# Split products for queries, keys and values, and a reordered attention loop, in a one-core block of state-space mixer, sliding-window attention and quantised feed-forward

## The chip, the cores and the metric

One Trainium2 chip, one core of it. The metric is the device time of one execution in microseconds. The core has five engines that run their own instruction streams and meet through semaphores: PE (TensorE, matrix products), DVE (VectorE), ACT (ScalarE), POOL (GpSimd) and SP, which issues DMAs. PE takes its operands from SBUF and writes PSUM, here one tensor `bank` of eight banks of 512 fp32 columns.

## The reference

`x` has 8 batches of 128 tokens of width 256. The reference computes, in order:

```
h  = x @ W.T + scaled low-rank adapter of the batch
x1 = x + layernorm(scan mixer(h) * silu(z)) @ W_out.T        # 32 heads of 64, state 64
q, k, v = x1 @ Wq.T, x1 @ Wk.T, x1 @ Wv.T                    # 8 query heads, 4 key/value heads of 32
q, k = rms norm, then rotary positions;  new k, v are written to a paged cache
o  = softmax(mask(q k^T / 16)) v over the last 128 positions;  a = o @ Wo.T
out = x1 + bitlinear(gelu(bitlinear(a, w1)), w2)             # rows to 8 bits, weights to -1, 0, 1
```

Queries, keys and values have to keep nearly fp32 precision, because the scores and the 8-bit rounding behind them amplify an error.

## The kernel before, in words

The work has three stages. The mixer (0 to 300 us of the span) runs eight groups of heads in a loop; the change doesn't touch it. It forms its products from operands split in a high part (type F32R) and a low part: high by high, high by low and low by high, three single passes that add in PSUM.

The projection stage (300 to about 376 us) goes batch by batch. PE's order for batch n is `project(n, 0, 10)`, `square_sum(n)`, `turned(n-1)` (two transposes of the finished row tile `x1`), `project(n, 10, 16)` and `qkv(n-1)`. `normed(n)` on DVE (lines 1041 to 1060) makes `x1` from the projection, with one square root by ACT in the middle (`deviation`). ACT copies the transposed rows from bank 6 to `x1T`, and `qkv` multiplies them by `wqkv`, both fp32. The first four batches (n below `QL` = 4) get queries, keys and values, 512 columns, the last four keys and values alone, 256; their queries come later, in `query_rows(4..7)`. `squares`, `qk_norm`, the products on POOL (line 576) and `rotate_keys` finish a key, and SP writes it to a scratch in HBM (line 405). ACT and DVE quantise the feed-forward weights in the same time (`weights_squared`, lines 763 to 774).

Between the stages the new keys and values come back: POOL's `written(b)` (line 593) gathers the rows of the cache window by indirect DMA, two for each batch. DVE and ACT norm the queries of the last four batches (`query_norm`, `query_squares`), two before this round trip and two after it, and POOL rotates them (`query_products`, line 582) between its gathers.

The attention loop runs iteration n on every engine at once, and the engines' orders are written out by hand. On PE (lines 1663 to 1683): `scores(n+1)`, `probabilities(n, 0, 2)` (transposes of exponentials through banks 5 and 6), `ffn_input(n-2)` (transposes of quantised rows through bank 7), `keys(n+2)`, `attention_out(n-1)`, `probabilities(n, 2, 4)`, `hidden(n-2)` into banks 3 and 4, `rounded(n-3)` (transposes of the quantised hidden rows, as fp16, through bank 6), `weighted(n)` into bank 7 and `ffn_output(n-3)` into bank 0. `scores` use banks 1 to 4. On ACT (lines 810 to 843): copies of the probabilities, the quantised rows (line 818), keys (796), the attention output (826), Gelu of the hidden rows (833), the rounded hidden rows from fp16 to bf16 with the magic number taken off (840), and eight exponentials (787); a table is loaded before Gelu and again before the exponentials. On DVE (lines 1278 to 1311): reciprocal and product for the attention output `oT` (1285, 1289), the output rows (1296), `masked(n+1)` (a mask of 128 by 256 from a threshold, line 1225, then eight maxima, line 1233), `low_keys(n+2)`, and `quantised` twice, for the attention output and for the hidden rows (lines 1257 to 1267).

A wait that shapes the loop: `ffn_input(n-2)` waits for the `oT` of iteration n, since both use bank 7, and `weighted(n)` waits for ACT's copy of the attention output for the same reason.

Of the kernel before, what the change touches and what calls it, by code (L numbers as in the profile page):

```python
# [16 lines left out]
F32 = mybir.dt.float32  # L17
# [8 lines left out]
P = 128  # L26
# [69 lines left out]
def build(nc, d, out):  # L96
    ctx = ExitStack()
    with ctx:
# [102 lines left out]
        s_wout, s_x1, s_x1t, s_x1e = sems("wout x1 x1t x1e")  # L201
# [75 lines left out]
        x1T = sb("x1T", [P, B, KD, P])  # L277
        wqkv = sb("wqkv", [P, KD, 512])
# [17 lines left out]
        w2_in = sb("w2_in", [P, FFT * DM])  # L296

        maskb = y_flat[:, 11264:11776].rearrange("p (s n) -> p s n", s=2)
# [30 lines left out]
        w1 = kv_new[:].rearrange("p b n -> p (b n)")  # L329
        w2 = w2_in[:]  # L330
        wr = nwt[:]

# [23 lines left out]
        def _(sp):  # L356
# [38 lines left out]
            sp.dma_start(wqkv[:], d["wqkv"]).then_inc(s_wqkv, 16)  # L395
# [17 lines left out]
        def _(pool):  # L413
# [191 lines left out]
            for n in range(B):  # L605
                written(n)
                if n == 0:
                    query_products(QL)
                    query_products(QL + 1)
                if n in (1, 2):  # L610
                    query_products(QL + 1 + n)

        @block.scalar
        def _(act):
# [111 lines left out]
            def query_squares(m):  # L726

                s = m % 2
                act.wait_ge(s_q, m - QL + 1)
                if m >= QL + 2:  # L730
                    act.wait_ge(s_qmsq, m - QL - 1)
                nc.scalar.activation(sq[:, s, 0:QW], bank[:, m, 0:QW], ACT.Square).then_inc(s_qsq, 1)
                act.wait_ge(s_qmsq, m - QL + 1)
                nc.scalar.activation(rms[:, s, 0:AH], msq[:, s, 0:AH], ACT.Sqrt).then_inc(s_qrms, 1)

            def weights_squared(a):
# [5 lines left out]
                nc.scalar.activation(wr[:, a, :], w, ACT.Square, accum_out=wss[:, a:a + 1]).then_inc(s_wss, 1)  # L742

            act.wait_ge(s_ang, 1)
            nc.scalar.activation(trig[:].rearrange("p a b i -> p (a b i)"), rc.rearrange("p a b i -> p (a b i)"),
                                 ACT.Sin).then_inc(s_sin, 1)
            for n in range(B):
# [4 lines left out]
                nc.scalar.copy(x1T[:, n, :, :].rearrange("p k n -> p (k n)"), bank[:, 6, 0:DM]).then_inc(s_x1e, 1)  # L752
# [23 lines left out]
            for m in range(QL, B - 1):  # L776
                query_squares(m)
# [29 lines left out]
            query_squares(B - 1)  # L807
            keys_out(1)
            exps(0)
            for n in range(B + 3):  # L810
# [16 lines left out]
                if n < B:  # L827
                    probabilities_out(n, 2, 4)
                if 0 <= n - 2 < B:
# [922 lines left out]
```

## Time and profile before

| | us |
|---|---|
| median of three runs | 510.06 (509.46 to 511.65) |
| profiled execution, whole | 505.31 |
| its span | 503.5 |
| PE busy | 450.6 (89%) |
| DVE busy | 346.4 (69%) |
| ACT busy | 247.5 (49%) |
| POOL busy | 133.8 (27%) |

The profile shows one execution; its times count from the start of the span. A busy share is a mean over stages with different bounds, so it says little about one stage: the windows, the chain of waits and the timeline do. PE's busy time includes products whose ends are modelled.

### The profile page before, as it was taken

To read this page: it belongs to the slowest core of one execution; us is meant where nothing else is said; L and a number is where in the kernel's file an instruction comes from. 1 tells how busy PE (TensorE), PEld (TensorE's weight loads), DVE (VectorE), ACT (ScalarE), POOL (GpSimd) and SP (SyncE) were. 2 spreads that over 40 slices of the span, in tenths; PEclk is the share of its full clock that TensorE was granted. 3 is DMA by queue.
4 is the path that set the end of the run, shared out by engine and by line. 5 is a ranking of instruction groups with operands and counts; after the bars stand their busy time and mean duration, and the time that the engine had idled before them with its cause. 6 is when DMAs were issued, how large, how long until landed. Compare 5 with 4: busy or idle time off the path is not lost.

```text
span 503.5 us, 9661 instructions
## 1 busy us (share of the span) xinstructions
PE 450.6 (89%) x3522; PEld 364.4 (72%) x3522; DVE 346.4 (69%) x690; ACT 247.5 (49%) x459; POOL 133.8 (27%) x146
## 2 busy tenths in 40 slices
PE   6899999999999999999999999999982787776754
PEld 2379889889788798898897988788871554444533
DVE  0677795977948959769589476444556797777453
ACT  1253445435544544446355252322441989998732
POOL 1674522504204114023031003534127630000000
PEclk9999999999999999999999999999995799999778
DMA  7456324424432334223331009011011110000000
GB/s 260 190 112 234 82 93 83 126 79 74 120 89 70 110 83 102 81 81 110 96 70 42 1 1 336 12 53 33 10 33 33 42 36 1 12 10 12 12 11 31
DMA packets 26906, 38.63 MB, mean 77 GB/s; under 512 B 2869, under 2 KB 22841, under 8 KB 26496
## 3 DMA queue, kind: packets, MB, share of 16 engines
q1 hardware_dynamic: 25472, 35.98, 24.6%
q0 software_dynamic: 1408, 2.33, 1.7%
q8 instruction: 14, 0.23, 0.2%
q14 instruction: 12, 0.10, 0.1%
HBM read 36.96 MB, written 2.23 MB: 78 GB/s over the span
## 4 chain that ended last, share of the span: by engine, by line
PE 74%; ACT 10%; DVE 6%; issue 4%; DMA 3%; SPq 1%; POOL 1%; ACTq 0%; DVEq 0%; POOLq 0%
PE bank L1458 11%; PE bank L1377 7%; PE bank L1357 6%; PE bank L1425 6%; PE bank L1359 6%; PE bank L1360 6%; PE bank L1392 4%; PE bank L1406 3%; PE bank L1405 3%; PE bank L1404 3%; PE bank L1393 3%; PE bank L1394 3%; PE bank L1416 3%; ACT nwt L787 2%; DMA woutT<-in_woutT 2%
## 5 line engine op out<-in xcount | busy, mean ns | idle before, releaser
L944 DVE TENSOR_TENSOR_SCAN dec<-dec,con 128x1024 f32<-128x1024 f32 x32 | 76.1, 2379 | 2.8 <-DMA dec<-dec_scratch 2.8
L633 ACT COPY bcT<-bank 128x512 f32<-128x512 f32 x64 | 37.4, 586 | 49.5 <-PE bank L1360 49.5
L1458 PE MATMUL bank<-woutT,y_T 128*128 128x257 f32 x256 | 58.0, 380 | 0.0
L670 ACT ACTIVATE sz<-bank 128x512 f32<-128x512 f32 x32 | 19.1, 598 | 73.9 <-PE bank L1394 70.5
L970 DVE TENSOR_TENSOR gT<-bank,dec 128x512 f32<-128x512 f32 x64 | 40.8, 679 | 21.1 <-PE bank L1377 20.9
L1458 PEld LDWEIGHTS bank<-woutT,y_T 128*128 128x128 f32 x256 | 48.0, 190 | 8.1 <-issue 1.9
L1357 PE MATMUL bank<-h0hi,wbc_hi 128*128 128x512 f32 x128 | 52.4, 410 | 0.6 <-ACT bcT L633 0.6
L1359 PE MATMUL bank<-h0lo,wbc_hi 128*128 128x512 f32 x128 | 50.0, 391 | 0.0
L1360 PE MATMUL bank<-h0hi,wbc_lo 128*128 128x512 f32 x128 | 49.9, 390 | 0.0
L982 DVE TENSOR_TENSOR ysum<-bank,xd 128x512 f32<-128x512 f32 x32 | 22.1, 689 | 33.8 <-PE bank L1425 23.9
L534 POOL TENSOR_SCALAR woutT<-woutT,gam 128x256 f32<-128x256 f32 x16 | 14.8, 924 | 103.7 <-PE bank L1425 103.7
L1392 PE MATMUL bank<-h0hi,wxz_hi 128*128 128x256 f32 x128 | 39.5, 308 | 0.0
L1377 PE MATMUL bank<-bcT 64*128 64x128 f32 x512 | 37.2, 285 | 0.0
L1405 PE MATMUL bank<-wxz_lo,h0hi 128*128 128x256 f32 x128 | 36.2, 283 | 0.0
L1404 PE MATMUL bank<-wxz_hi,h0hi 128*128 128x256 f32 x128 | 36.2, 283 | 0.0
L1406 PE MATMUL bank<-wxz_hi,h0lo 128*128 128x256 f32 x128 | 36.2, 283 | 0.0
L1394 PE MATMUL bank<-h0hi,wxz_lo 128*128 128x256 f32 x128 | 36.1, 282 | 0.0
L1393 PE MATMUL bank<-h0lo,wxz_hi 128*128 128x256 f32 x128 | 36.1, 282 | 0.0
L1377 PEld LDWEIGHTS bank<-bcT 64*128 64x128 f32 x512 | 31.1, 187 | 6.6 <-issue 5.6
L1425 PE MATMUL bank<-gT,x_sb 128*64 128x128 f32 x512 | 35.0, 279 | 0.1
L1425 PEld LDWEIGHTS bank<-gT,x_sb 128*64 128x64 f32 x512 | 27.3, 136 | 5.5 <-issue 5.0
L1357 PEld LDWEIGHTS bank<-h0hi,wbc_hi 128*128 128x128 f32 x128 | 24.0, 187 | 10.1 <-ACT bcT L633 3.3
(242 smaller groups left out, 1019.0 us busy)
## 6 DMA issues: line engine op xcount, KB each, us to landing
dec<-dec_scratch SPq DMA_DIRECT2D x32, 512.0 KB, 5.2
wbc<-in_wbc SPq DMA_DIRECT2D x8, 512.0 KB, 6.0
wxz<-in_wxz SPq DMA_DIRECT2D x8, 512.0 KB, 3.5
woutT<-in_woutT SPq DMA_DIRECT2D x1, 2080.0 KB, 11.4
x<-in_x SPq DMA_DIRECT2D x2, 512.0 KB, 4.9
kv_new<-in_w SPq DMA_DIRECT2D x1, 1024.0 KB, 7.8
w_in<-in_w SPq DMA_DIRECT2D x1, 1024.0 KB, 10.0
newkv_scratch<-kvrow SPq DMA_DIRECT2D x8, 128.0 KB, 1.7
```

The source lines that it names most:

```text
L944: nc.vector.tensor_tensor_scan(of, of, eye, 0.0, ALU.mult, ALU.add).then_inc(s_scan, 1)
L1357: nc.tensor.matmul(bank[:, u % 2, :], wbc_hi[:, k, ms], h0hi[:, k, sl], start=k == 0, stop=False)
L1359: nc.tensor.matmul(bank[:, u % 2, :], wbc_hi[:, k, ms], h0lo[:, k, sl], start=False, stop=False)
L1360: last = nc.tensor.matmul(bank[:, u % 2, :], wbc_lo[:, k, ms], h0hi[:, k, sl], start=False, stop=k == KD - 1)
L1377: last = nc.tensor.matmul(bank[:, 2 + 2 * s + e, b * PT + i * T:b * PT + (i + 1) * T], bcT[rows, i, ts], bcT[rows, 2 + i, ts], start=True, ...
L1392: nc.tensor.matmul(to, wxz_hi[:, k, zs], h0hi[:, k, pair], start=k == 0, stop=False)
L1393: nc.tensor.matmul(to, wxz_hi[:, k, zs], h0lo[:, k, pair], start=False, stop=False)
L1404: nc.tensor.matmul(to, h0hi[:, k, ts], wxz_hi[:, k, 0:GW], start=k == 0, stop=False)
L1405: nc.tensor.matmul(to, h0hi[:, k, ts], wxz_lo[:, k, 0:GW], start=False, stop=False)
L1406: last = nc.tensor.matmul(to, h0lo[:, k, ts], wxz_hi[:, k, 0:GW], start=False, stop=k == KD - 1)
L1425: last = nc.tensor.matmul(bank[e * HP:(e + 1) * HP, 6, i * PT + b * T:i * PT + (b + 1) * T], x_sb[:, s, b * GW + h * HP:b * GW + (h + 1) * ...
L1458: last = nc.tensor.matmul(bank[:, 4 + n % 2, 0:DM + 1], y_T[:, c, n * T:(n + 1) * T], woutT[:, c, 0:DM + 1], start=c == 0, stop=c == FT - 1)
```

## The change

- `qkv` and `query_rows` use rows and weights in high and low parts (F32R) in three passes. ACT copies the high part of the transposed rows to `x1h`, DVE subtracts it from bank 6 to get `x1l` (`low_rows`). The weights land in the last rows of `q_all` and are split once, by ACT and DVE, ahead of the first `normed`. Rows of the first four batches keep two places in turn, those of the last four one each.
- The feed-forward weights land in the two halves of `nwt` and are rounded in place; their squares are dumped in `kv_new`. `w2_in` goes.
- The query norms of the last four batches are split in sums, roots and scaling and interleaved ahead of the gathers; two scalings come after the first mask. POOL gathers two batches before the first query products.
- All eight masks are made once, as bf16, before the loop; `masked` no longer makes one. `low_keys(1)` stands inside the first mask, and the rotations of the last three batches' queries inside the first two iterations.
- `hidden` writes banks 5 and 6, the rounded rows are transposed through bank 4. PE's order is now `probabilities(n, 2, 4)` before `keys(n+2)`, and `weighted(n)` before `rounded(n-3)`. ACT copies all probabilities before the keys.
- The rounded hidden rows are taken from PSUM by DVE (a subtraction of the magic number) instead of ACT, between the two quantisations.

```
 # placement
-        x1T = sb("x1T", [P, B, KD, P])
-        wqkv = sb("wqkv", [P, KD, 512])
+        x1h = sb("x1h", [P, 2 + B - QL, KD, P], F32R)
+        x1l = sb("x1l", [P, 2 + B - QL, KD, P], F32R)
+        wqkv_hi = sb("wqkv_hi", [P, KD, 512], F32R)
+        wqkv_lo = sb("wqkv_lo", [P, KD, 512], F32R)
-        maskb = y_flat[:, 11264:11776].rearrange("p (s n) -> p s n", s=2)
+        maskb = y_flat[:, 11264:12288].bitcast(BF16).rearrange("p (b n) -> p b n", b=B)
-        w1 = kv_new[:].rearrange("p b n -> p (b n)")
-        w2 = w2_in[:]
         wr = nwt[:]
+        w1, w2 = wr[:, 0, :], wr[:, 1, :]
+        wsqd = kv_new[:].rearrange("p b n -> p (b n)")
+        wqkv = q_all[:, B - 4:B, :].rearrange("p a n -> p (a n)").rearrange("p (k n) -> p k n", k=KD)
...
 # GpSimd
             for n in range(B):
                 written(n)
-                if n == 0:
+                if n == 1:
                     query_products(QL)
                     query_products(QL + 1)
-                if n in (1, 2):
-                    query_products(QL + 1 + n)
+                if n in (2, 3):
+                    query_products(QL + n)
...
 # ScalarE, before and in the projection
+            act.wait_ge(s_wqkv, 16)
+            nc.scalar.copy(wqkv_hi[:], wqkv).then_inc(s_wqh, 1)
             act.wait_ge(s_ang, 1)
...
-                nc.scalar.copy(x1T[:, n, :, :].rearrange("p k n -> p (k n)"), bank[:, 6, 0:DM]).then_inc(s_x1e, 1)
+                if 2 <= n < QL:
+                    act.wait_ge(s_qkv, n - 1)
+                nc.scalar.copy(x1h[:, rows_of(n), :, :].rearrange("p k n -> p (k n)"), bank[:, 6, 0:DM]).then_inc(s_x1e, 1)
...
 # ScalarE, the loop
+                if n < B:
+                    probabilities_out(n, 2, 4)
                 if n + 2 < B:
                     keys_out(n + 2)
...
-                if n < B:
-                    probabilities_out(n, 2, 4)
...
-                    nc.scalar.activation(hid[:, s, :], bank[:, 3:5, :].rearrange("p a n -> p (a n)"),
+                    nc.scalar.activation(hid[:, s, :], bank[:, 5:7, :].rearrange("p a n -> p (a n)"),
                                          ACT.Gelu, scale=back[:, 0, n - 2:n - 1]).then_inc(s_gelu, 1)
-                if 0 <= n - 3 < B:
-                    m = n - 3
-                    act.wait_ge(s_gt, m + 1)
-                    if m >= 2:
-                        act.wait_ge(s_f, m - 1)
-                    nc.scalar.activation(gqT[:, 1 - s, :], bank[:, 6, :].bitcast(F16), ACT.Identity,
-                                         bias=magic[:, 2:3]).then_inc(s_gte, 1)
...
 # VectorE, projection
+            def low_rows(n):
+                dve.wait_ge(s_x1e, n + 1)
+                if 2 <= n < QL:
+                    dve.wait_ge(s_qkv, n - 1)
+                at = rows_of(n)
+                nc.vector.tensor_tensor(x1l[:, at, :, :].rearrange("p k n -> p (k n)"), bank[:, 6, 0:DM],
+                                        x1h[:, at, :, :].rearrange("p k n -> p (k n)").bitcast(F32), ALU.subtract).then_inc(s_x1l, 1)
             angles()
+            dve.wait_ge(s_wqh, 1)
+            nc.vector.tensor_tensor(wqkv_lo[:], wqkv, wqkv_hi[:].bitcast(F32), ALU.subtract).then_inc(s_wql, 1)
             for n in range(B):
+                if n:
+                    low_rows(n - 1)
                 normed(n)
...
 # VectorE, before the loop
-            query_norm(QL)
-            query_norm(QL + 1)
+            query_sums(QL)
+            query_sums(QL + 1)
+            query_roots(QL)
+            query_scaled(QL)
+            query_sums(QL + 2)
+            query_roots(QL + 1)
+            query_scaled(QL + 1)
+            query_sums(QL + 3)
+            query_roots(QL + 2)
+            query_roots(QL + 3)
...
             dve.wait_ge(s_wq, 4)
+            dve.wait_ge(s_wout, B)
+            for n in range(B):
+                nc.vector.tensor_scalar(maskb[:, n, :], jm, thr[:, n:n + 1], NEG, ALU.is_lt, ALU.mult).then_inc(s_dve, 1)
+                step.next()
+            dve.wait_ge(s_dve, step.now())
+            low_keys(0)
+            masked(0)                       # low_keys(1) after its fourth maximum
             rotate_queries(QL)
-            query_norm(QL + 2)
-            low_keys(0)
-            query_norm(QL + 3)
-            masked(0)
-            low_keys(1)
-            for m in range(QL + 1, B):
-                rotate_queries(m)
+            query_scaled(QL + 2)
+            query_scaled(QL + 3)
...
 # VectorE, the loop
                 if n + 2 < B:
                     low_keys(n + 2)
+                if n == 0:
+                    rotate_queries(QL + 1)
+                if n == 1:
+                    rotate_queries(QL + 2)
+                    rotate_queries(QL + 3)
                 if 0 <= n - 1 < B:
...
                     quantised(ao_sb[:, 1 - s, :], xq[(n - 1) % 4], 0, n - 1, s_xq)
+                if 0 <= n - 3 < B:
+                    m, t = n - 3, 1 - s
+                    dve.wait_ge(s_gt, m + 1)
+                    if m >= 2:
+                        dve.wait_ge(s_f, m - 1)
+                    nc.vector.tensor_scalar(gqT[:, t, :], bank[:, 4, :].bitcast(F16), HALF_MAGIC, None, ALU.subtract).then_inc(s_gte, 1)
                 if 0 <= n - 2 < B:
...
 # TensorE (query_rows in the same way)
-                for k in range(KD):
-                    last = nc.tensor.matmul(qkv_bank(n)[:, cols], x1T[:, n, k, :], wqkv[:, k, cols],
-                                            start=k == 0, stop=k == KD - 1)
+                for part, (x, w) in enumerate(((x1h, wqkv_hi), (x1h, wqkv_lo), (x1l, wqkv_hi))):
+                    if part == 2:
+                        pe.wait_ge(s_x1l, n + 1)
+                    for k in range(KD):
+                        last = nc.tensor.matmul(qkv_bank(n)[:, cols], x[:, rows_of(n), k, :], w[:, k, cols],
+                                                start=part + k == 0, stop=part + k == KD + 1)
...
                             if n and e == 0 and part == 0:
                                 pe.wait_ge(s_max, 8 * n - 8 + 2 * g + 2)
-                                if n >= 4 and g == 2:
-                                    pe.wait_ge(s_gelu, n - 3)
+                                if n >= 5 and g == 3:
+                                    pe.wait_ge(s_gte, n - 4)
...
                         pe.wait_ge(s_pte, 4 * n + q - 1)
-                        if q == 1 and n >= 4:
-                            pe.wait_ge(s_gte, n - 3)
+                        if q == 0 and n >= 3:
+                            pe.wait_ge(s_gelu, n - 2)
...
             def hidden(m):
                 pe.wait_ge(s_xte, m + 1)
-                pe.wait_ge(s_max, 8 * min(m + 4, B))
+                pe.wait_ge(s_pte, 4 * min(m + 3, B))
...
             def rounded(m):
                 pe.wait_ge(s_gq, m + 1)
-                pe.wait_ge(s_pte, 4 * min(m + 4, B))
+                pe.wait_ge(s_max, 8 * min(m + 5, B))
...
                     ffn_input(n - 2)
+                if n < B:
+                    probabilities(n, 2, 4)
                 if n + 2 < B:
                     keys(n + 2)
                 if 0 <= n - 1 < B:
                     attention_out(n - 1)
-                if n < B:
-                    probabilities(n, 2, 4)
                 if 0 <= n - 2 < B:
                     hidden(n - 2)
+                if n < B:
+                    weighted(n)
                 if 0 <= n - 3 < B:
                     rounded(n - 3)
-                if n < B:
-                    weighted(n)
                 if 0 <= n - 3 < B:
                     ffn_output(n - 3)
```

## Rows read from the trace of the kernel before

**Rows 1.** Windows: from:to, us, busy (instructions) per engine, PEclk, DMA.
```profile
365.00:370.00 5.00, 5.00 (x28) 4.44 (x28) 2.06 (x7) 2.48 (x3) 1.78 (x2) 1.00 0.09 30
382.00:386.00 4.00, 0.66 (x2) 0.29 (x2) 1.92 (x4) 0.00 (x0) 3.82 (x6) 0.50 0.12 33
```
**Rows 2.** Chain of waits, mixer and projection: start us, us, what.
```profile
270.93 0.23 PE bank L1360
...
296.13 0.12 PE bank L1405
...
315.77 1.72 PE bank L1493 x4
...
353.10 0.86 PE bank L1493 x4
```
**Rows 3.** Timeline of ACT at the projection's start: start us, us, what.
```profile
308.73 1.28 ACT L711 ACT_TABLE_LOAD   x1
```
**Rows 4.** Line 959: ns min/median/max, first and last start, forms.
```profile
L959 DVE TENSOR_TENSOR wxz_lo<-wxz,wxz_hi x7: 1193/1194/1199, 67.2 to 270.7; 128x1024 fp32r<-128x1024 f32 x7
```
**Rows 5.** Timeline of the head of attention.
```profile
384.31 0.45 PE L1548 MATMUL bank<-con,kv_old 128*128 128x128 f32 x1 [8.05 <-DMA kv_new<-newkv_scratch,wini]
...
389.50 0.42 DVE L1233 CUSTOM_DVE_ANT_0 nwt<-bank,y_T 128x256 f32<-128x256 f32 x1
...
392.98 0.89 DVE L1166 TENSOR_TENSOR q_all<-rbuf 128x128 f32<-128x128 f32 x4
...
398.86 0.64 PE L1645 MATMUL bank<-y_T,kv_old 128*32 128x256 f32 x8 [0.74 <-ACT y_T L804]
...
409.90 0.42 DVE L1289 TENSOR_TENSOR y_T<-bank,y_T 128x256 f32<-128x256 f32 x1
```
**Rows 6.** Timeline of one period of the loop.
```profile
442.44 1.75 DVE L1285 RECIPROCAL y_T<-bank 128x256 f32<-128x256 f32 x1
...
444.22 0.42 DVE L1289 TENSOR_TENSOR y_T<-bank,y_T 128x256 f32<-128x256 f32 x1
...
444.79 0.27 PE L1585 MATMUL bank<-ident,y_T 128*128 128x128 f16 x2
...
447.12 1.10 PE L1611 MATMUL bank<-woT,y_T 128*128 128x256 f32 x4 [1.21 <-ACT y_T L818]
...
448.06 1.04 PE L1601 MATMUL bank<-con,nwt 128*128 128x128 f32 x8
...
448.94 1.03 PE L1620 MATMUL bank<-w1q,y_T 128*128 128x512 bf16 x4
...
449.78 0.35 DVE L1267 TENSOR_SCALAR y_T<-y_T,qscale 128x256 f32<-128x256 f32 x1
...
450.45 0.64 PE L1645 MATMUL bank<-y_T,kv_old 128*32 128x256 f32 x8
...
451.34 1.11 ACT L833 ACTIVATE y_T<-bank,back 128x1024 f32<-128x1024 f32 x1
451.34 1.05 PE L1645 MATMUL bank<-y_T,ones 128*32 128x256 f32 x16
...
454.85 1.75 DVE L1285 RECIPROCAL y_T<-bank 128x256 f32<-128x256 f32 x1
```
**Rows 7.** Groups by shape, 370 to 504: line, form, count; busy us, mean ns; idle before.
```profile
L840 ACT ACTIVATE y_T<-bank,magic 128x1024 bf16<-128x1024 f16 x8 | 8.9, 1107 | 2.2 <-PE bank L1629 2.2
...
L1267 DVE TENSOR_SCALAR y_T<-y_T,qscale 128x1024 f32<-128x1024 f32 x8 | 6.0, 754 | 0.3
...
L1252 DVE TENSOR_TENSOR kq_lo<-bank,kq_hi 128x512 fp32r<-128x512 f32 x6 | 4.1, 691 | 0.0
...
L1225 DVE TENSOR_SCALAR y_T<-con,thr 128x256 f32<-128x256 f32 x8 | 3.0, 380 | 0.0
```
**Rows 8.** Timeline of the last batch: `oT`, and ScalarE's copy behind it.
```profile
469.05 0.42 DVE L1289 TENSOR_TENSOR y_T<-bank,y_T 128x256 f32<-128x256 f32 x1
...
471.33 0.47 ACT L818 ACTIVATE y_T<-bank,magic 128x256 bf16<-128x256 f16 x1
```

More of the change, by code:

```diff
@@ L775, in _ @@
             squares(B - 1)
-            for m in range(QL, B - 1):
-                query_squares(m)
+            query_squares(QL)
+            query_squares(QL + 1)
+            query_roots(QL)
+            query_squares(QL + 2)
+            query_roots(QL + 1)
+            query_squares(QL + 3)
+            query_roots(QL + 2)
+            query_roots(QL + 3)
             def exps(n):
@@ L806, in _ @@
             keys_out(0)
-            query_squares(B - 1)
             keys_out(1)
@@ L1135, in query_norm, with query_roots, query_scaled @@
                 dve.wait_ge(s_dve, step.next())
+                if m >= QL + 2:
+                    dve.wait_ge(s_qrms, m - QL - 1)
                 nc.vector.tensor_scalar(msq[:, s, 0:AH], ss[:, s, 0:AH], 1.0 / HD, RMS_EPS, ALU.mult, ALU.add).then_inc(s_qmsq, 1)
+            def query_roots(m):
+                s = m % 2
                 dve.wait_ge(s_qrms, m - QL + 1)
+                if m >= QL + 2:
+                    dve.wait_ge(s_qqn, m - QL - 1)
                 nc.vector.reciprocal(rinv[:, s, 0:AH], rms[:, s, 0:AH]).then_inc(s_dve, 1)
                 dve.wait_ge(s_dve, step.next())
+            def query_scaled(m):
+                s = m % 2
                 if m >= QL + 2:
@@ L1198, in _ @@
                                             ALU.min).then_inc(s_wclip, 1)
+            low_rows(B - 1)
             dve.wait_ge(s_rot, products_before(B - 1))
@@ L1218, in _, with low_keys @@
             nc.vector.tensor_copy(ident16[:], ident).then_inc(s_qall, 1)
+            def low_keys(n):
+                w = 2 * P if n < 2 else 4 * P
+                dve.wait_ge(s_kte, n + 1)
+                if n >= 2:
+                    dve.wait_ge(s_sc, 4 * n - 4)
+                nc.vector.tensor_tensor(kq_lo[:, n % 2, 0:w], bank[:, 0, 0:w], kq_hi[:, n % 2, 0:w].bitcast(F32),
+                                        ALU.subtract).then_inc(s_klo, 1)
             def masked(n):
                 s = n % 2
-                if n >= 2:
-                    dve.wait_ge(s_max, 8 * n - 8)
-                nc.vector.tensor_scalar(maskb[:, s, :], jm, thr[:, n:n + 1], NEG, ALU.is_lt,
-                                        ALU.mult).then_inc(s_dve, 1)
-                dve.wait_ge(s_dve, step.next())
                 if n >= 2:
@@ L1501, in query_rows @@
                 if m == QL + 2:
-                    pe.wait_ge(s_x1e, B)
+                    pe.wait_ge(s_x1l, B)
                 if m == QL + 3:
                     pe.wait_ge(s_qn, B - 1)
-                for k in range(KD):
-                    last = nc.tensor.matmul(bank[:, m, 0:QW], x1T[:, m, k, :], wqkv[:, k, 0:QW], start=k == 0, stop=k == KD - 1)
+                for part, (x, w) in enumerate(((x1h, wqkv_hi), (x1h, wqkv_lo), (x1l, wqkv_hi))):
+                    for k in range(KD):
+                        last = nc.tensor.matmul(bank[:, m, 0:QW], x[:, rows_of(m), k, :], w[:, k, 0:QW],
+                                                start=part + k == 0, stop=part + k == KD + 1)
                 last.then_inc(s_q, 1)
@@ L1523, in _ @@
                 if n == 1:
-                    pe.wait_ge(s_wqkv, 16)
+                    pe.wait_ge(s_wql, 1)
                 if n:
@@ L1616, in hidden @@
                 pe.wait_ge(s_xte, m + 1)
-                pe.wait_ge(s_max, 8 * min(m + 4, B))
+                pe.wait_ge(s_pte, 4 * min(m + 3, B))
                 for c in range(2):
                     for k in range(KD):
-                        last = nc.tensor.matmul(bank[:, 3 + c, :], xqT[:, m % 2, k, :], w1q[:, k, c * 512:(c + 1) * 512],
+                        last = nc.tensor.matmul(bank[:, 5 + c, :], xqT[:, m % 2, k, :], w1q[:, k, c * 512:(c + 1) * 512],
                                                 start=k == 0, stop=k == KD - 1)
@@ L1626, in rounded @@
                 pe.wait_ge(s_gq, m + 1)
-                pe.wait_ge(s_pte, 4 * min(m + 4, B))
+                pe.wait_ge(s_max, 8 * min(m + 5, B))
                 for c in range(FFT):
-                    last = nc.tensor.transpose(bank[:, 6, c * 64:(c + 1) * 64].bitcast(F16),
+                    last = nc.tensor.transpose(bank[:, 4, c * 64:(c + 1) * 64].bitcast(F16),
                                                low_half(gq[m % 2], c), ident16[:])
```

39 lines of the change are left out of this document (20 added, 19 removed).

## The prediction
> **What bounds the kernel now.** I read the windows first. The diff touches nothing before 300 us of the span (the mixer), so only the last 200 us matter. From 300 to 370 us (output projection, normalisation, queries, keys and values) TensorE is busy 5.00 of every 5 us at its upper level, 2.4 GHz; when it then waits, the granted clock is 0.50, which is 1.2 GHz [rows 1]. The chain of waits says the same: over the projection it is made of PE pieces alone, and `qkv` is one of them, 1.72 us for a batch with queries (four) and 0.86 us for one without (two before the last projection ends) [rows 2].
>
> In the attention loop the timeline shows a period: the reciprocal starts at 442.44 and again at 454.85, 12.41 us per batch [rows 6]. TensorE transposes the quantised rows as soon as the attention output `oT` is written (444.22 + 0.42 = 444.64, transposes at 444.79). In the last batch, where the same `oT` stands at 469.47, ScalarE takes these transposes only at 471.33 [rows 8]: it was still in its exponentials and copies. So ScalarE is the bound there.
>
> **Projection: three passes.** Each fp32 product becomes three of high and low parts, for two halves of the contraction six. The mixer has such products: on the chain 0.23 us for 512 columns, 0.12 us for 256 [rows 2]. So 1.72 becomes 6 x 0.23 = 1.38 and 0.86 becomes 0.72. On the path that gains 4 x 0.34 + 2 x 0.14 = 1.6 us. The last two passes wait for `low_rows`, a new VectorE subtraction of 256 columns (under 0.69, the price of 512 [rows 7]). VectorE is busy 2.06 of 5 us here [rows 1] and the projection's second part stands between, so it is covered. Without that cover, or if a wait inside a product exposes a weight load, all of it can go: ends 0 and 1.6. I take 1.6, because the rows are of the very kind of product. For batch 7 nothing is gained: its low rows are made while the four passes that don't need them run.
>
> The weights' own splitting puts a ScalarE copy and a VectorE subtraction ahead of the first `normed`; that subtraction takes 1.194 us in the mixer [rows 4]. The first variance comes 1.2 us later, but ScalarE could not have used it sooner: a table load holds it from 308.73 to 310.01 [rows 3]. Cost 0, at worst 1.2. That weights land in other buffers and the squares are dumped elsewhere costs nothing: same bytes, same instructions, later readers.
>
> **Head of attention, 377 to 410 us.** The query norms move into the round trip of the new keys through the cache, where VectorE waits. keys(0) start at 384.31, when the gather has landed, and the first maximum runs at 389.50, after two norms and a mask [rows 5]. Without those it could run near 387.4: 2.1 us earlier. That does not last. Low keys(1), now inside the first mask, wait for a gather; keys(2) stand behind transposes at the half clock; VectorE has four rotations where it had none. Counting through this stretch of the timeline in the new order (an estimate), `weighted`(0) starts at 397.0 (398.86 today) and `oT`(0) stands at 401.1. From there VectorE needs what it needs per batch in the loop, from `oT` to the end of the input quantisation: 449.78 + 0.35 - 444.64 = 5.5, less the mask 0.38, plus four rotations 0.9 [rows 5 to 7]; then the reciprocal and `oT`(1), 2.2. That is 409.3; today 409.90 + 0.42 = 410.3. Gain 1.0; ends -1.0 (a gather lands late) and 2.1.
> The masks, made once, are 8 x 0.38 = 3.0 us [rows 7], placed where VectorE waits for the gather. I take 0; without that cover 3.0 in the head, of which the loop's seven masks would give most back.
>
> **The loop decides.** ScalarE loses the rounded activations, 1.107 us per batch [rows 7]. VectorE loses the mask and gains this rounding: 1024 fp16 elements in PSUM to bf16; I call its time g. No row has it. The same operation on 1024 fp32 elements in SBUF takes 0.754; a subtraction of 512 fp32 columns from PSUM takes 0.691, twice that is 1.38 [rows 7]. Ends 0.75 and 1.38; I take 0.75, the row with the same operation and count.
> The Trainium skill (VectorE: DVE Perf Modes, "The perf-mode tier table (the rule you actually need)") caps a one-input operation on PSUM at two elements per cycle, and the page gives that rate only where all is 16-bit, as here; fp32 goes at one. Its cycle table makes 0.66 us of it, an estimate, and no run here shows it. By it the period below would be 11.5 instead of 11.6, and it speaks against rival 1, whose price is that of fp32.
>
> One period of the new order, counted from `oT` written = 0, all prices from [rows 6]:
> - TensorE: transposes of the quantised rows from 0.15, 0.27; probabilities 0.88 (448.06 to 448.94); keys, half as many and a drain, 0.65; attention output 0.94 (447.12 to 448.06); hidden 1.03. Done at 3.9.
> - ScalarE: table load and Gelu, from 448.94 + 1.03 = 449.97 to 452.45, 2.48. Done at 6.4.
> - TensorE meanwhile: `weighted`, which now stands before the rounding's transposes, 450.45 to 452.39 = 1.94, issued from 3.8; then those transposes, 0.6. Done at 6.3.
> - VectorE: free at 5.1. The rounding, in its queue ahead of the quantisation, runs 6.3 to 7.05; then the quantisation, 452.45 to 454.85 = 2.40; then the reciprocal and the next `oT`, 442.44 to 444.64 = 2.20.
> Period 7.05 + 2.40 + 2.20 = 11.65. ScalarE alone would allow 12.41 - 1.0 = 11.4 (0.1 of the rounding overlaps today). So the wait for ScalarE becomes one for VectorE's queue, and 0.75 of 1.0 us per batch stays.
>
> From 409.3: the first period has no rounding (6.4 + 2.40 + 2.20 = 11.0), then four of 11.65: the last `oT` at 466.9, ScalarE's copy 0.45 later at 467.35, where today it is at 471.33 [rows 8]. Gain 4.0, the head's 1.0 in it. In the batch after that the rounding stands before the quantisation (+0.75) and the probability transposes before the copy's wait instead of behind it (about -0.7): even. Of the last three roundings, each cheaper by 0.36, one stands before a quantisation that was ready (+0.75 once) and transposes come earlier for the other two; I count 0.3 gained, ends -0.7 and 0.8.
>
> **Sum.** 1.6 + 4.0 + 0.3 = 5.9 us. The profiled execution took 505.3 us (span 503.5 and 1.8 around it), so 499.4. The median of the runs shown is 4.75 higher, 510.06, and I assume the change keeps that distance: 504.
>
> **Rivals.**
> 1. VectorE becomes the bound. With g = 1.38 the period is 12.28 and each of four batches gives back 0.63, the tail 1.1: gain 2.3, time 507.8. For it: VectorE's large PSUM rows are no faster than that, 0.691 for 512 columns [rows 7]. Against: those are fp32.
> 2. Slower. The quantisation stands in order behind a rounding that waits for TensorE, which waits for `weighted`. The period passes today's once the rounding ends later than 12.41 - 4.60 = 7.8. With g = 1.38 and transposes done at 7.3, each of the three waits new to TensorE's order costing 0.3, it is 13.3: 1.65 more than forecast in four batches, 6.6, and 1.1 in the tail: 511.8. For it: today's order has these transposes before `weighted`. Against: VectorE's slack of 1.2 us ahead of them must be used up first, and g must be at its upper end.
> 3. The change doesn't do what it says: six passes cost as much as the four inside an fp32 product, because loads and a wait are exposed. Then 505.6. Against: 0.12 per pass in the mixer, each with a load.
> 4. Better: the head keeps its 2.1 us and the tail its 0.8, together 1.6 more: 502.4; with the clock raised earlier in the head 501.
>
> **Chances.** Forecast 0.55 (its own range 502.5 to 506.0), rival 1 0.20, rival 2 0.07, rival 3 0.08, rival 4 0.10. The range 500.7 to 508.5 leaves out rival 2 and the far end of 1 and 4. About 0.5%, 2.5 us, is what a measurement of this kernel can tell from no change, so faster means below 507.5: the forecast, 3, 4 and a quarter of 1, 0.78; same 0.16; slower 0.06.
>
> **What would show it.** Right: `qkv` pieces of 1.38 and 0.72 us on the chain, with TensorE full to the end of the projection; reciprocals 11.3 to 11.9 apart; a rounding of 0.65 to 0.8 on VectorE, idle just before it for TensorE's transposes. Wrong: a period of 12.2 or more; a rounding above 1.1; the first `normed` late enough for TensorE to wait in the projection; the first maximum not before 388.5 less the projection's 1.6. If the first reciprocal comes more than 3 us earlier than today, I read the head too timidly.

## The result, and the profile after

The changed kernel takes 495.4 us (median of four runs, 493.8 to 497.6) against 509.8 for the kernel before: a ratio of 0.972, 95% interval 0.967 to 0.977. In later runs beside those of before it was 495.4 again against 510.35, ratio 0.971 (0.969 to 0.974). The forecast was 504.0, its range 500.7 to 508.5: the direction was right, the size was not. The profiled execution took 493.8 us, span 491.8; that of before took 505.3. So the two profiles differ by 11.5 us and the timed runs by 14.4 to 15.0, where I had forecast 5.9 for both. Two timed runs of before (590 and 1113 us) stand far outside the others and are left out of everything that follows.

**Projection.** The chain of waits of the kernel after (start, us, engine, tile, line, pieces) answers [rows 2]: 1.72 has become 1.38 and 0.86 has become 0.71, as worked out. `mu` of batch 7, the first step of its normalisation, waits for the projection's last product and starts at 368.31 instead of 369.97. Rows of after, then the one of before:

```profile
315.76 1.38 PE bank L1552 x6
351.75 0.71 PE bank L1552 x6
...
368.31 0.16 DVE mu L1058
```

```profile
369.97 0.16 DVE mu L1045
```

**Head.** The timeline of after (start, us, engine, line, operation, shape, idle time before and what ended it) has the places of [rows 5]: the keys start 1.77 us earlier, the first maximum 3.63, `weighted`(0) 3.93, `oT`(1) 3.54.

```profile
382.54 0.45 PE L1609 MATMUL bank<-con,kv_old 128*128 128x128 f32 x1 [8.20 <-DMA kv_new<-newkv_scratch,wini]
...
385.87 0.42 DVE L1284 CUSTOM_DVE_ANT_0 nwt<-bank,y_T 128x256 f32<-128x256 f32 x1 [1.74 <-PE bank L1626]
...
394.93 0.64 PE L1706 MATMUL bank<-y_T,kv_old 128*32 128x256 f32 x8 [0.26 <-ACT y_T L825]
...
406.36 0.42 DVE L1334 TENSOR_TENSOR y_T<-bank,y_T 128x256 f32<-128x256 f32 x1
```

**One period of the loop**, timeline of after; [rows 6] is its counterpart. `oT` is written at 429.98. Hidden (L1681) starts 2.70 us after that, the rounding (L1362) stands on VectorE for 0.69 us behind 0.85 us of waiting for the transposes (L1690), the quantisation of the gelu's rows starts at 436.55, and the next `oT` 11.14 us after the last.

```profile
429.56 0.42 DVE L1334 TENSOR_TENSOR y_T<-bank,y_T 128x256 f32<-128x256 f32 x1
...
432.68 0.81 PE L1681 MATMUL bank<-w1q,y_T 128*128 128x512 bf16 x3
...
434.31 1.05 PE L1706 MATMUL bank<-y_T,ones 128*32 128x256 f32 x16
...
434.87 1.11 ACT L853 ACTIVATE y_T<-bank,back 128x1024 f32<-128x1024 f32 x1
...
435.29 0.62 PE L1690 MATMUL bank<-ident,y_T 128*128 128x128 f16 x8
435.95 0.69 DVE L1362 TENSOR_SCALAR y_T<-bank 128x1024 bf16<-128x1024 f16 x1 [0.85 <-PE bank L1690]
...
436.55 1.21 DVE L1300 TENSOR_REDUCE amax<-y_T 128x1 f32<-128x1024 f32 x1
...
438.91 1.75 DVE L1330 RECIPROCAL y_T<-bank 128x256 f32<-128x256 f32 x1
...
440.70 0.42 DVE L1334 TENSOR_TENSOR y_T<-bank,y_T 128x256 f32<-128x256 f32 x1
```

**The periods, and TensorE's clock in them.** The windows from one `oT` to the next (length; busy us of PE, PEld, DVE, ACT, POOL with their counts; then the granted clock, DMA share, GB/s). Of after, periods 2-3, 3-4, 5-6 and 6-7 (numbered by the batches whose `oT` bound them):

```profile
416.44:429.56 13.12, 10.49 (x101) 7.73 (x102) 9.79 (x31) 11.48 (x22) 0.00 (x0) 0.87 0.01 1
429.56:440.70 11.14, 8.74 (x101) 6.16 (x102) 10.01 (x33) 9.84 (x18) 0.00 (x0) 1.00 0.04 14
...
451.86:462.66 10.80, 7.64 (x73) 4.88 (x74) 9.40 (x31) 9.85 (x18) 0.00 (x0) 1.00 0.04 12
462.66:473.46 10.80, 6.33 (x65) 4.04 (x66) 6.58 (x14) 5.17 (x8) 0.00 (x0) 0.94 0.05 14
```

The same of before, 2-3, 4-5 and 6-7:

```profile
420.66:431.81 11.15, 8.74 (x99) 5.89 (x100) 9.36 (x31) 10.21 (x18) 0.00 (x0) 1.00 0.01 1
...
444.22:456.63 12.41, 9.43 (x103) 6.23 (x104) 9.75 (x32) 11.22 (x20) 0.00 (x0) 1.00 0.04 12
...
469.05:482.92 13.87, 9.00 (x71) 6.17 (x70) 5.97 (x13) 7.65 (x13) 0.00 (x0) 0.75 0.03 11
```

From the fourth batch on, a period in which the clock is 1.00 (2.4 GHz) throughout is 12.41 us before and 11.14 or 10.80 after. In before's last one TensorE was at 0.50 (1.2 GHz) for half the time. Period 2-3 went the other way: 11.15 at full clock before, 13.12 at 0.87 after.

By stretch, before less after in the two profiles: projection 1.66; head to `oT`(1) 1.88; periods 1-2 0.68, 2-3 -1.97, 3-4 1.27, 4-5 1.25, 5-6 1.62, 6-7 3.07; from `oT`(7) to the last output's addition 2.21. Sum 11.67.

### The profile page after: what moved, and what is told of

The parts are those of the page before. It is cut to its first block, busy times and chain, and to the rows that moved or that the text cites. A ratio compares the mean times of both kernels' runs of the same rounds, so it can differ in the third digit from the quotient of the medians.

```text
span 491.8 us, 9713 instructions
## 1 busy us (share of the span) xinstructions
PE 444.0 (90%) x3539; PEld 364.8 (74%) x3546; DVE 355.3 (72%) x707; ACT 241.4 (49%) x452; POOL 133.9 (27%) x146
## 4 chain that ended last, share of the span: by engine, by line
PE 79%; DVE 10%; DMA 3%; ACT 3%; issue 3%; SPq 1%; POOL 0%; DVEq 0%; POOLq 0%; ACTq 0%
PE bank L1514 11%; PE bank L1433 7%; PE bank L1413 7%; PE bank L1481 6%; PE bank L1415 6%; PE bank L1416 6%; PE bank L1448 4%; PE bank L1462 3%; PE bank L1461 3%; PE bank L1460 3%; PE bank L1449 3%; PE bank L1450 3%; PE bank L1472 3%; DVE y_T L1330 3%; DMA woutT<-in_woutT 2%
```

## Experiments

**The engine of the rounding against the new banks and order.** Two kernels separate them. The first is after with only the rounding's engine turned back:

```diff
-nc.vector.tensor_scalar(gqT[:, t, :], bank[:, 4, :].bitcast(F16), HALF_MAGIC, None, ALU.subtract)   # VectorE
+nc.scalar.activation(gqT[:, 1 - s, :], bank[:, 4, :].bitcast(F16), ACT.Identity, bias=magic[:, 2:3])  # behind the Gelu
```

> The kernel after with the rounding of the feed-forward rows back on ScalarE behind Gelu; banks and TensorE's order stay new. Theory (the rounding's engine shortens the loop): the period between attention outputs goes from 11.15 back to 11.9 to 12.4 us and the whole takes 4 to 6 us more than after. Rival (the other banks and the new order of TensorE shorten the loop, the engine doesn't matter): a period of 11.4 or less, the whole within 1.5 us of after.

Measured: 498.7 to 502.3 us in three runs at mean clocks 0.965 to 0.975, 506.8 to 507.9 in three at 0.945 to 0.948. The ratio to before, from the first three, is 0.979 (0.974 to 0.985), about 4 us above after's 0.972, and its interval just overlaps after's; the median of all six, 504.5, is 9 above. The profile is of the run of 506.8. Its two periods at full clock:

```profile
431.74:444.46 12.72, 9.53 (x106) 6.45 (x106) 9.50 (x32) 11.92 (x22) 0.00 (x0) 1.00 0.04 12
444.46:456.53 12.07, 9.13 (x102) 6.15 (x103) 9.49 (x32) 11.27 (x20) 0.00 (x0) 1.00 0.04 13
```

On average these are 12.40, so banks and order alone do not shorten a full-clock period of before (12.41) at all. The theory holds, though one period lies above its range. The second is before with only the engine changed (banks and order old):

```diff
-nc.scalar.activation(gqT[:, 1 - s, :], bank[:, 6, :].bitcast(F16), ACT.Identity, bias=magic[:, 2:3])
+nc.vector.tensor_scalar(gqT[:, t, :], bank[:, 6, :].bitcast(F16), HALF_MAGIC, None, ALU.subtract)   # ahead of the quantisation
```

> The kernel before with one thing done: the rounding of the feed-forward rows moves from ScalarE to VectorE, ahead of its quantisation; banks, TensorE's order and all else stay old. Theory (the engine of the rounding is the lever, banks and order only make room): the period at TensorE's upper level falls from 12.41 to 11.0 to 11.6 us and the whole by 5 to 9 us. Rival (the new banks and order are needed for it, since in the old ones the gelu's and the rounding's banks hold back the scores and the probabilities): a period of 11.9 or more, the whole less than 3 us below before.

Measured: 507.9 us, ratio 0.996 (0.995 to 0.998): 1.9 us faster, the rival's size. Its full-clock period is 11.80, between the two forecasts:

```profile
446.16:457.96 11.80, 9.20 (x101) 6.27 (x102) 10.35 (x34) 10.32 (x20) 0.00 (x0) 1.00 0.04 13
457.96:471.99 14.03, 10.50 (x73) 7.05 (x74) 9.95 (x32) 9.85 (x19) 0.00 (x0) 0.76 0.03 10
```

The timeline of that period shows what the old banks and the old order cost. Hidden (L1619) starts 3.90 us after `oT` was written (446.58) instead of 2.70; 0.45 of that is its wait for the maxima (mx), whose banks it fills and ahead of it stands the second half of the probabilities' transposes, which after does earlier. VectorE has rounded long before, and waits 1.13 us for the gelu:

```profile
450.48 0.81 PE L1619 MATMUL bank<-w1q,y_T 128*128 128x512 bf16 x3 [0.45 <-DVE mx L1226]
...
452.00 0.68 DVE L1305 TENSOR_SCALAR y_T<-bank 128x1024 bf16<-128x1024 f16 x1
...
453.81 1.22 DVE L1250 TENSOR_REDUCE amax<-y_T 128x1 f32<-128x1024 f32 x1 [1.13 <-ACT y_T L833]
```

So at full clock: 12.41 before, 11.80 with the engine alone, 12.07 to 12.72 with banks and order alone, 11.14 with both. The engine is worth 0.61 by itself; banks and order are worth 0.66 more once the engine has moved, and nothing without it. And the engine alone loses most of its 0.6 us per period to the clock: three of its last four periods dip (are longer, at a clock below 1.00).

**Was before's first profile typical?** The same kernel again:

> The kernel before once more, for a second profile. Theory (its first profile, 505.3 us at a mean clock of 0.965, was a lucky one: 17 others lie between 0.949 and 0.962): 507 to 512 us, mean clock 0.950 to 0.960, the added time in periods or head and tail stretches where TensorE is at 0.50, the others unchanged to 0.1 us. Rival (profile and timed runs differ for another reason): 505 us again at 0.965.

Measured, in one run: 513.4 us at 0.949. The windows of its periods 3-4 to 6-7:

```profile
436.62:449.04 12.42, 9.39 (x102) 6.25 (x104) 9.76 (x33) 11.23 (x20) 0.00 (x0) 1.00 0.04 13
449.04:463.13 14.09, 10.78 (x102) 7.49 (x104) 9.85 (x33) 11.32 (x20) 0.00 (x0) 0.88 0.03 10
463.13:477.18 14.05, 9.57 (x73) 6.66 (x75) 9.25 (x32) 10.85 (x19) 0.00 (x0) 0.84 0.03 10
477.18:491.04 13.86, 8.93 (x70) 6.14 (x70) 5.98 (x14) 7.64 (x13) 0.00 (x0) 0.75 0.03 11
```

Three dips where the first profile had one, 1.4 to 1.7 us each. Period 2-3 dipped too, 12.16 at 0.86 against 11.15, and 3.2 us more were lost at 20 to 40 us (windows at 0.78 and 0.88), ahead of all that the diff touches. In the 49 other timed runs of before beside the experiments (507.7 to 513.9 us) the mean clock was 0.949 to 0.962, never the 0.965 of its first profile. Beside the last four kernels ten runs at 0.952 took 510.2 to 511.9 us and four at 0.958 took 508.1 to 508.6: some 3 us for 0.006, which is 6 us (2 x 0.006 x 508) spent at the lower level. Carried on to 0.965, that gives the 505 of the profile (an estimate). The theory holds in its direction; time and clock lie just outside its ranges, since it had not named the mixer.

And after once more:

> The kernel after once more, for a second profile and a time beside those of the same runs. Theory (the new loop keeps TensorE at its upper level between the fourth and the last batch): 494 to 497 us, mean clock 0.966 to 0.974, periods 3 to 7 within 0.1 us of 11.15, 11.15, 10.80, 10.80. Rival (its first profile was as lucky as that of before): at least one of these periods above 12 us.

Measured: 495.4 us (494.7 to 495.9), clocks 0.969 to 0.972, periods 11.13, 11.13, 10.81, 10.80: the theory again. Its period 2-3 dips as in the first profile (13.15).

**Does the clock cause those long periods, or go with them?** Idle products keep TensorE busy in three waits of before around 465 to 472 us (bank 1 is no longer read there):

```diff
+pe.wait_ge(s_max, 8 * B)
+nc.tensor.matmul(bank[:, 1, :], ident, con[:, C_EYE:C_EYE + 512], start=True, stop=True)   # at three places, once each
```

> The kernel before with three idle fp32 products of 128x512 on TensorE, into a bank of scores no longer read, where TensorE waited at 465, 467 and 470.3 us (it is at 0.52 from 468 on). Theory (TensorE's lower level made the last full period, 13.87 us against 12.41, and the end): that period comes to 12.3 to 12.7, TensorE stays at 1.00 there, and the whole takes 1.2 to 2.5 us less than before. Rival (VectorE and ScalarE set this stretch, the level is a symptom): the period stays within 0.4 of 13.87 and the whole within 0.7 us of before.

Measured: 509.15 us, ratio 0.999 (0.996 to 1.002). The windows of this kernel's periods 2-3 and 6-7:

```profile
421.86:434.28 12.42, 10.09 (x98) 6.89 (x100) 9.46 (x31) 10.21 (x18) 0.00 (x0) 0.86 0.01 1
471.53:483.94 12.41, 7.99 (x71) 4.76 (x72) 5.98 (x14) 7.60 (x13) 0.00 (x0) 1.00 0.04 12
```

The filled period falls from 13.87 (13.86 in the second profile of before) to 12.41: there the clock is the cause of 1.46 us. But the whole hardly moved (0.76 us below before's median beside it): in this profile period 2-3, in code that the edit doesn't touch, dipped (12.42 against 11.15), and from 484 us on TensorE stayed at 0.50 for 15 us. The dip in 2-3 need not come from the filling, since the unfilled kernel's second profile has it too. Theory right on the place, rival nearly right on the sum.

The same in every period of before's loop (`awake(b, k)` below is k such products into bank b): one product into bank 5 ahead of the attention output's, one into bank 1 ahead of the feed-forward output.

```diff
+if 2 <= n < B: pe.wait_ge(s_pte, 4 * n + 1); awake(5, 1)      # ahead of attention_out(n - 1)
+if 3 <= n < B: awake(1, 1)                                    # ahead of ffn_output(n - 3)
```

> The kernel before with one idle fp32 product of 128x512 in each of two waits of TensorE in every period of the loop (ahead of the attention output's product and ahead of the feed-forward output). Theory (the timed runs of before lie above its first profile because the loop's waits let TensorE fall to the lower level, 1.4 to 1.7 us each time): no period above 12.6 in the profile, mean clock 0.960 to 0.970, the whole 2 to 5 us below before and its runs closer together. Rival (as when three places were filled: the level falls at other places): periods of 14 us still stand, the whole within 1 us of before.

Measured: 508.3 us, ratio 0.996 (0.994 to 0.999), clocks 0.955 to 0.972. Periods 3-4 to 5-6 are all 12.41, two others still dip (12.89, 13.95). About 2 us gained: the direction of the theory, the lower end of its size, since the fillers cost too (period 1-2 is 11.20 against 10.76). Its runs did not come closer together (505.7 to 511.1 us against 508.1 to 511.9): there the theory missed.

**The same cure in after.** Eight products in the head's wait for the keys, two in the loop, three ahead of the last batch's transposes:

```diff
+awake(3, 8)                      # head, once the queries' norms are done
+if n == 2: awake(0, 1)           # ahead of probabilities and ahead of ffn_input
+if n == B: pe.wait_ge(s_max, 8 * B); awake(1, 3)
```

> The kernel after with idle fp32 products of 128x512 on TensorE into banks that nobody reads: eight in the head's wait for the gathered keys, two around the waits of the period in which its profile shows the lower level (2 to 3), three in the wait ahead of the last batch's input transposes. Theory (TensorE's level sets 0.3 to 0.4 us per us at 1.2 GHz, as the kernel before's own runs scatter): the filled stretches stay at 1.00, scores(0) and probabilities(0) take half their time, period 2 to 3 comes to 11.0 to 11.4, the mean clock is above 0.983 and the whole is 3 to 6 us below after. Rival (the level then falls at other places, as it did in the filled kernel before, where the period was mended and the whole stayed): the whole within 1 us of after.

Measured: 494.2 us, ratio 0.969 (0.966 to 0.973): 1.2 below after, the expectation missed. The two in the loop were a batch too early (period 1-2 10.72 instead of 10.08, 2-3 still 12.70), and in the head the clock held past 384 us and then fell all the same in the wait for the second batch's keys. One batch later (`n == 3`):

> The kernel after with idle fp32 products as in the filled kernel after, but the two in the loop one batch later, where the lower level in fact stands (the waits ahead of probabilities(3) and of the transposes behind it). Theory (the level costs 1.6 us in that period and 0.8 in the tail): period 2 to 3 falls from 13.1 to 11.1 to 11.6 us, period 1 to 2 is 10.1 again, the whole is 1.5 to 4 us below the kernel after of the same runs. Rival (the level falls elsewhere instead): period 2 to 3 mended, the whole within 0.8 us of after.

Measured: 493.5 us, ratio 0.966 (0.964 to 0.969). The windows of its periods 2-3 and 6-7:

```profile
417.23:428.75 11.52, 9.29 (x102) 6.17 (x102) 9.62 (x31) 11.24 (x22) 0.00 (x0) 1.00 0.01 1
...
461.82:474.19 12.37, 10.42 (x71) 6.16 (x72) 6.57 (x14) 5.26 (x8) 0.00 (x0) 0.86 0.03 11
```

Period 2-3 lost its 1.6 us; in the profiled run 6-7 took them back. In the median 1.9 us stay (after beside it: 494.7 to 495.9 us, this kernel 491.8 to 493.6), the lower end of the theory.

**The rounding's transposes ahead of `weighted`**, one exchange in TensorE's order of after:

```diff
+rounded(n - 3)
 weighted(n)
-rounded(n - 3)
```

> The kernel after with one thing turned back: the transposes of the feed-forward rows stand before weighted on TensorE, as in the kernel before. Theory (the rounding on VectorE waits 0.85 us for these transposes, which stand behind weighted, and the quantisation waits for the rounding): the period falls from 11.15 to 10.5 to 10.8 us, the whole takes 1.5 to 3.5 us less than after. Rival (weighted, now later, or the wait of these transposes for the maxima becomes the bound): period 11.0 or more, whole not less than 0.5 us below after.

Measured: 495.1 us, ratio 0.970 (0.965 to 0.974), not to be told from after; period 10.99 instead of 11.14, so the rival in size. Its timeline says why:

```profile
445.64 0.61 PE L1690 MATMUL bank<-ident,y_T 128*128 128x128 f16 x8
...
446.93 0.69 DVE L1362 TENSOR_SCALAR y_T<-bank 128x1024 bf16<-128x1024 f16 x1
...
448.33 1.22 DVE L1300 TENSOR_REDUCE amax<-y_T 128x1 f32<-128x1024 f32 x1 [0.71 <-ACT y_T L853]
```

The rounding no longer waits, and VectorE now waits 0.71 us for the Gelu: the bound went back to ScalarE. In after the two ends lie close (Gelu 435.98, transposes 435.91), so taking one away gains little. Its profile is also 1.4 us longer than after's in period 6-7 (12.18 at 0.83) and 1.0 shorter in 2-3 (12.11 at 0.86), so the whole by itself does not decide.

Both together, that exchange and the fillers one batch later:

> The same filled kernel with the transposes of the feed-forward rows ahead of weighted: the best that the runs so far point to. Theory (the gains add): 1.5 to 4.5 us below after, periods 10.6 to 11.0. Rival (TensorE, waiting in other places, falls to the lower level in the loop as the swapped order alone did in its seventh period, 12.18): within 0.8 us of after.

Measured: 491.7 us (489.8 to 495.6), ratio 0.966 (0.962 to 0.969), the fastest kernel of the case: 3.7 us below after beside it. Periods 10.48, 10.99, 10.99, 10.62, 10.61, all at 1.00. The swap's own share is not secured: the interval overlaps with that of the fillers alone.

**The projection's products.** After with `x1h` and `wqkv_hi` in fp32 and one fp32 product instead of three:

```diff
-for part, (x, w) in enumerate(((x1h, wqkv_hi), (x1h, wqkv_lo), (x1l, wqkv_hi))):
+pe.wait_ge(s_x1l, n + 1)
+nc.tensor.matmul(qkv_bank(n)[:, cols], x1h[:, rows_of(n), k, :], wqkv_hi[:, k, cols], start=k == 0, stop=k == KD - 1)
```

> The kernel after with its projection products in fp32 again (two per batch instead of six; the low rows are still made, but zero). Theory: the three passes are worth 1.6 us on the path and nothing downstream takes it back, so mu of batch 7 comes 1.6 to 1.7 us later than after's 368.31 and the whole takes 1.4 to 2.0 us more than after. Rival: the new keys' round trip through the cache hides it, the whole moves by less than 0.6 us.

Measured: 497.9 us, ratio 0.976 (0.972 to 0.980): 2.5 us above after, though the intervals overlap; in the profiles `mu` of batch 7 is 2.2 later and the whole 2.2 longer. More than 1.6, for a reason of my own making: the wait for the low rows now stands ahead of all products and shows once (0.44 us idle), where in after the first four passes cover it. The first product so starts 0.36 later than in after (316.12 for 315.76) and takes 1.95 instead of 1.72. The gain lasts to the end; the rival falls.

```profile
316.12 1.95 PE L1550 MATMUL bank<-wqkv_hi,x1h 128*128 128x512 f32 x4 [0.44 <-DVE x1l L1199]
```

**The head's order.** After with VectorE's and GpSimd's old order of scalings and rotations, and the mask made per batch:

```diff
-for n in range(B): nc.vector.tensor_scalar(maskb[:, n, :], ...)
-low_keys(0); masked(0); rotate_queries(QL); query_scaled(QL + 2); query_scaled(QL + 3)
+rotate_queries(QL); query_scaled(QL + 2); low_keys(0); query_scaled(QL + 3); masked(0)
...   # low_keys(1) and the other rotations behind masked(0), the mask inside masked, GpSimd's products one batch earlier
```

> The kernel after with VectorE's and GpSimd's order of the head as in the kernel before: the last queries' scaling and a rotation ahead of the first maxima, the rotations right behind them, the mask made in each batch. Theory (the norms' place is what brings the first maximum forward, and most of it lasts): the first maximum comes 1.5 to 2.5 us later than in after and the whole takes 1.0 to 2.5 us more than after. Rival (the head's gain is taken back behind the gathers and the keys of the next batches, as I forecast for 1.1 of 2.1 us, or more): the whole within 0.6 us of after.

Measured: 496.6 us, ratio 0.975 (0.970 to 0.979), 1.2 above after, which these intervals do not tell apart. Its profile decides better, counted from mu of batch 7 (370.13 here, 368.31 after), since this run had lost 1.7 us in the mixer: the first maximum comes 17.80 us after it, in after 17.56, in before 19.53. So this order is worth 0.2 there, not 1.5, and 0.5 by `oT`(1): the theory falls. The row shows why: here too VectorE waits for the scores ahead of its first maximum (1.26 us, in after 1.74, in before not at all), so its order hardly matters to that place. What I left in place, the sums and roots of the norms that are now made earlier, is then what took VectorE off the path there; that was not tried alone. Periods 3-4 to 6-7 are 11.13, 11.14, 10.80, 10.81, as in after: a mask per batch costs the new loop nothing.

```profile
387.93 0.42 DVE L1286 CUSTOM_DVE_ANT_0 nwt<-bank,y_T 128x256 f32<-128x256 f32 x1 [1.26 <-PE bank L1621]
```

## Why the prediction was wrong

**Right.** The projection (1.66 for 1.6; the weights' splitting makes the first mu 1.26 us later, 309.51 for 308.25, and nobody waits). The first maximum: 387.4 less the projection's 1.6 is 385.8; it ran at 385.87. The mechanism of the loop: ScalarE's wait becomes one in VectorE's queue, behind transposes that stand behind `weighted`. The rounding takes 0.69 us, within the 0.65 to 0.8 that I had named. By the Trainium skill (VectorE: DVE Perf Modes, "The perf-mode tier table (the rule you actually need)", with the same page's cycle table) the estimate was 0.66, and the trace agrees to 0.03. Its rate for 16-bit data in PSUM is what spoke against rival 1. No run showed that rival or rival 2. The result lies beyond rival 4, the best that I had listed (501).

**The step that failed first: "The median of the runs shown is 4.75 higher, 510.06, and I assume the change keeps that distance".** The distance after is 1.6, so 3 of the 8.6 us missing are here. The sum was made against a run of before with an unusually high clock (0.965; its timed runs have 0.949 to 0.962). The second profile of the old kernel loses 1.4 to 1.7 us in each of its last three periods; in both profiles of after no period from 3-4 to 6-7 is lengthened, while the two of before have one and three such. I took one execution's clock as a property of the kernel, and the distance as one that a change leaves alone. The rest is in the profiles themselves: 0.9 in the head, 1.25 in the loop, 1.7 in the batch after it and 1.9 in the tail.

**The second: "Period 7.05 + 2.40 + 2.20 = 11.65".** At full clock the periods are 10.08 (I had 11.0), 11.52 (with the fillers one batch later), 11.13, 11.13, 10.81: 3 us less over five. In the period shown, TensorE is done with hidden 3.51 us after `oT` where I had 3.9 (keys take 0.44 where I had 0.65), the Gelu ends at 6.00 where I had 6.4, the rounding starts at 5.97 where I had 7.05 - 0.75 = 6.3, and the next instruction starts 0.60 behind it where I had added 0.75: 0.5 us less in all. In the first period, which has no rounding, the Gelu ends 5.48 us after `oT` instead of 6.4, since there the table load also starts 0.44 us ahead of hidden's end:

```profile
409.48 0.81 PE L1681 MATMUL bank<-w1q,y_T 128*128 128x512 bf16 x3
...
409.85 1.28 ACT L853 ACT_TABLE_LOAD   x1
...
411.15 1.11 ACT L853 ACTIVATE y_T<-bank,back 128x1024 f32<-128x1024 f32 x1
```

Banks and order carry half of the loop's gain once the engine has moved (11.80 to 11.14); I had counted along the new order without naming that as a term, so nothing was set aside for it being better than priced. Of these 3 us the dip in period 2-3 took back 1.6. So the profile shows 4.25 where I had 3.0, counted as in the prediction to ScalarE's copy behind the last batch's `oT`, which stands 7.79 us earlier than in [rows 8] (1.66 of it the projection's, 1.88 the head's):

```profile
463.54 0.47 ACT L838 ACTIVATE y_T<-bank,magic 128x256 bf16<-128x256 f16 x1
```

**The third: "even" for the batch after, and a tail of 0.3.** Period 6-7 gained 3.07 us. 1.46 of that is before's clock there, as the filled kernel shows, and 1.40 is the ScalarE wait that I had already counted (its copy stands 0.46 us behind the end of `oT` instead of 1.86); so without the clock "even" holds to about 0.2. The tail gained 2.21. Its part from the Gelu of batch 6 to that of batch 7 shrank from 5.88 to 4.10; timelines of before, then after:

```profile
488.37 1.11 ACT L833 ACTIVATE y_T<-bank,back 128x1024 f32<-128x1024 f32 x1 [1.40 <-PE bank L1620]
489.38 1.11 ACT L840 ACTIVATE y_T<-bank,magic 128x1024 bf16<-128x1024 f16 x1
...
491.42 0.28 PE L1585 MATMUL bank<-ident,y_T 128*128 128x128 f16 x2
...
494.25 1.11 ACT L833 ACTIVATE y_T<-bank,back 128x1024 f32<-128x1024 f32 x1 [2.04 <-PE bank L1620]
```

```profile
478.91 1.11 ACT L853 ACTIVATE y_T<-bank,back 128x1024 f32<-128x1024 f32 x1 [1.40 <-PE bank L1681]
479.40 0.69 DVE L1362 TENSOR_SCALAR y_T<-bank 128x1024 bf16<-128x1024 f16 x1 [0.59 <-PE bank L1690]
...
481.03 0.28 PE L1646 MATMUL bank<-ident,y_T 128*128 128x128 f16 x2
...
483.01 1.11 ACT L853 ACTIVATE y_T<-bank,back 128x1024 f32<-128x1024 f32 x1 [1.19 <-PE bank L1681]
```

On ScalarE the rounding queued behind the Gelu, and the last batch's transposes stood behind its output product; on VectorE it runs beside the Gelu and brings them 0.93 us forward (3.05 to 2.12 behind the Gelu's start). From the transposes to the next Gelu another 0.85, where before's hidden ran at 0.50 and after's at 1.00: that part is the clock's. The last 0.43 come behind that Gelu, with the last rounding (0.69 for 1.11). My 0.3 was three cheaper instructions less one wait; that the transposes come earlier I had named and priced at nothing.

**Head, 1.0 forecast, 1.88 measured.** Up to the first maximum right; then `oT`(0) stood 0.4 earlier than counted (399.14 for 401.1 less the projection's 1.6), and from it to `oT`(1) it took 7.64, not 8.2. "I read the head too timidly" was the case named for that.

**Open.** Why the new loop keeps TensorE at its upper level is not settled. The engine alone did not do it (three dips in four periods), nor did banks and order alone (13.27 and 13.60 us in the last two periods of that profile). When one place was filled, another was low in that profile, in code that the edit didn't touch; but the places also differ between two profiles of one kernel, so no run shows that the filling moves them.

## What to carry to other kernels

Before a sum is made against one profiled execution, compare its mean clock and time with those of the timed runs: where it is the best of them, the stretches that look full-clock by chance are where a change can gain or lose beyond all its instructions. Where one period has two engines ending within 0.1 us of each other, a change to either alone shows little, and the banks and the order behind them can count as much as the instruction that moves, without being worth anything alone. A long instruction moved to another engine is also moved out of a queue: ask what stood behind it there, in the tail too.

## What the runs showed of the hardware

- TensorE at 1.2 instead of 2.4 GHz in part of a period (clocks of 0.75 to 0.88) cost 1.0 to 1.7 us of 11.15 to 12.41 in the two profiles of before; in period 5-6 of its first profile, at 0.96, it cost nothing. Over whole runs it is about 0.5 us for each us at the lower level (an estimate, from the runs at 0.952 and 0.958). It fell after waits of TensorE, but not in the same waits from run to run.
- Idle products in a wait held the clock at 1.00 through it (the head of the filled kernels past 384 us, where after is at 0.50 from 378 on), and this did not keep it from falling in the next wait.
- The mixer's start too can lose time: six of the 14 profiles had a clock of 0.78 to 0.86 at 20 to 30 us and reached the projection's first `mu` 1.1 to 3.2 us later than the first profile of before or after; those with 1.00 there came at most 0.8 later.
- The rounding of 1024 fp16 elements in PSUM to bf16 took 1.11 us on ScalarE and 0.69 on VectorE.
